# Sixteen mixed expert tiles of a mixture-of-experts layer, set at every sixth place instead of last

## Chip, cores and metric

One core of one Trainium2 chip. The metric is the device time of one execution in microseconds. Five engines run their own instruction queues in order: TensorE (PE; its weight loads are PEld), VectorE (DVE), ScalarE (ACT), GpSimd (POOL) and SyncE (SP), which here only issues transfers. They meet at semaphores.

## What is computed

Two residual blocks over x of shape 2 x 2048 x 256, fp32. The first is a causal linear attention with 16 heads. The second, where the change is, is a mixture of experts with a shared expert:

```
scores = softmax(xf @ Wg); weights, indices = top_k(scores, 4)      # 4096 tokens, 32 experts
for e in range(32):
    tok, w = tokens that chose e, and their weights                  # at most 2048 rows
    y[tok] += (silu(xf[tok] @ W1[e]) * (xf[tok] @ W3[e])) @ W2[e] * w
y + (silu(xf @ Ws1) * (xf @ Ws3)) @ Ws2
```

D is 256, an expert's hidden width 128, the shared expert's 256. There are 16384 pairs of token and expert.

## The kernel before, in words

**Stages.** Up to about 272 us attention and routing: each token's normalised row is scattered to its four experts' lists in DRAM (xs), 320 floats a row with its weights and destinations. Then a part of the shared expert. From 284 to 536 us the expert stage. After it, the rest of the shared expert, the sum of each token's four expert rows (read back from ys in DRAM), and the output.

**Tiles of the expert stage.** A table made on the chip cuts the experts' lists into half blocks of 64 rows. There are NJ = 144 tiles of 128 rows: NU = 128 uniform ones, both halves of one expert, and NM = 16 mixed ones, whose halves may belong to two experts. `column(j, h)` (lines 91 and 92) says at which place of the two table rows, `brow` (where the block lies) and `erow` (which expert), tile j finds its entry: 0 to 127 for uniform tiles, 128 + 2n + h for half h of the n-th mixed one. `mixed(j)` (line 88) is true from j = 128 on, so the mixed tiles come last.

**Order of the work.** It is written out in software-pipelined loops, `pipelined(NJ, 3, step)`: in its step i every engine does its pieces for the tiles i, i-1, i-2 and i-3, always in the same order on its queue.

- SP (lines 339 to 357) loads tile j into one of eight buffers of xg, once the output of tile j-8 is finished (`y_done`). A uniform tile is one transfer of 128 rows (L355), a mixed one two of 64 (L350), each after a register load of its address from `brow`. Until place 48 it also stores padding rows between the loads (L335).
- PE (from line 862): T, two transposes of tile i (L866); M1, the product with W1 and W3 of tile i-1 (L880: four matmul instructions; for a mixed tile L875 and L876, four each, on the two halves of the columns); G, the transpose of the gated result of tile i-2 (L885); M2, the product with W2 of tile i-3 (L895, two instructions; mixed: L892 and L893, two each).
- ACT (from line 585): the copy of the transposed tile i out of PSUM (L588), silu of tile i-1 (L592), then the output of tile i-3: the destination column (L605) and the scaled rows (L606). A mixed tile takes two register loads of expert numbers, two copies of destinations (L599) and one scaled copy for each half (L600, L601).
- DVE (from line 1197): the copy of G (L1202), the product of the gate (L1206), and for a mixed tile two copies of its second expert's weights to a fixed place in x2T_all, since the PE program has a register for one expert only: W1 and W3 (L1209) in the step before the tile's T, W2 (L1213) in the step of its T. There are four such places (`second`, line 213), so a copy waits for M2 of the mixed tile four mixed tiles back.
- POOL (line 456 on) scatters the finished rows to ys (L458), one transfer a tile.

Buffers between PE, ACT and DVE are double, so M1 of tile i-1 waits for the copy L588 of that tile, which stands on ACT's queue behind the output of tile i-5.

The lines on which the order of ACT's queue hangs:

```
def expert_step(tile_of):
    if (a := tile_of(0)) is not None:
        ...
        act.copy(xgT[:, a.b], (pT0, pQV)[a.b][:, 0:D].rearrange("p (g m) -> p g m", g=KC)).then_inc(S["xT_done"], 1)
    if (a := tile_of(1)) is not None:
        ...
        act.activation(sge[:, a.b, :], pS[a.b][:, 0:F], ACT.Silu).then_inc(S["sge_done"], 1)
    if (a := tile_of(3)) is not None:
        wait(act, S["y_ps"], a.t + 1)
        ...
```

Of the kernel before, what the change touches and what calls it, by code (L numbers as in the profile page):

```python
# [25 lines left out]
P = 128  # L26
# [23 lines left out]
def wait(eng, sem, count, most=None):  # L50
    if count > 0:
        eng.wait_ge(sem, count if most is None else min(count, most))


def build(nc, X, Wq, Wv, q_norm_w, v_norm_w, Wg, W1, W2, W3, Ws1, Ws2, Ws3, out):
# [13 lines left out]
    NM = E // 2  # L69
    NU = PAIRS // P  # L70
    NJ = NU + NM
    PADS_BY = 48
# [12 lines left out]
    NG = T // TG  # L85
    assert D == 256 and d == 16 and F == 128 and FS == 256 and E == 32

    def mixed(j):
        return j >= NU

    def column(j, h=0):
        return P + 2 * (j - NU) + h if mixed(j) else j

    def load_count(j):
        return sum(32 if mixed(i) else 16 for i in range(j % 8, j + 1, 8))

    assert NU == P

    ctx = ExitStack()
    with ctx:  # L100
# [6 lines left out]
        def sem(name):  # L107
            return ctx.enter_context(nc.semaphore(name))
# [102 lines left out]
        y = gsh[:].rearrange("p b f t -> p (b f t)").rearrange("p (b c) -> p b c", b=8)  # L211

        def second(j):
            n = (j - NU) % 4
            return x2T_all[:, n % 2, n // 2 * 3 * D:(n // 2 + 1) * 3 * D]

        def w13_second(j, k):
            return second(j)[:, k * 2 * F:(k + 1) * 2 * F]

        def w2_second(j):  # L220
            return second(j)[:, KC * 2 * F:KC * 2 * F + D]
# [61 lines left out]
        S = {n: sem(n) for n in names}  # L283
# [17 lines left out]
        def _(sp):  # L301
# [39 lines left out]
            for j in range(NJ):  # L341
                wait(sp, S["y_done"], j - 7)
                if j == PADS_BY:
                    sp.wait_ge(S["padded"], 16 * E)
                if mixed(j):
                    for h in range(2):
                        r = block_at[(2 * j + h) % 4]
                        sp.reg_load(r, brow[0:1, column(j, h):column(j, h) + 1])
                        at = nc.s_assert_within(sp.snap(r), 0, E * STR, skip_runtime_bounds_check_because="a half block of the table")
                        sp.dma_start(xg[h * HB:(h + 1) * HB, j % 8, :], xs[bass.ds(at, HB)]).then_inc(loaded[j % 8], 16)  # L350
                else:
                    r = block_at[j % 4]
                    sp.reg_load(r, brow[0:1, column(j):column(j) + 1])
                    at = nc.s_assert_within(sp.snap(r), 0, E * STR, skip_runtime_bounds_check_because="a block of the table")
                    sp.dma_start(xg[:, j % 8, :], xs[bass.ds(at, P)]).then_inc(loaded[j % 8], 16)  # L355
                if j < PADS_BY and j % 3 < 2:
                    store_pad(2 * (j // 3) + j % 3)
# [110 lines left out]
        def _(act):  # L468
# [110 lines left out]
            def expert_of(a, h=0):  # L579
                r = number[h][a.r4]  # L580
                act.reg_load(r, erow[0:1, column(a.t, h):column(a.t, h) + 1])
                return nc.s_assert_within(act.snap(r), 0, E - 1, skip_runtime_bounds_check_because="the table holds experts 0 .. E-1 only")
# [77 lines left out]
        def _(pe):  # L660
# [190 lines left out]
            def expert_of(a):  # L851
                return nc.s_assert_within(pe.snap(number[a.r4]), 0, E - 1, skip_runtime_bounds_check_because="the table holds experts 0 .. E-1 only")

            def w13_of(e, k):
                return w13[:, bass.ds(e, 1), k, :, :].rearrange("p a n f -> p (a n f)")

            def w2_of(e):
                return w2[:, bass.ds(e, 1), :].rearrange("p a c -> p (a c)")

            def expert_step(tile_of):  # L860
                if (a := tile_of(0)) is not None:
                    pe.reg_load(number[a.r4], erow[0:1, column(a.t):column(a.t) + 1])
                    pe.wait_ge(loaded[a.r8], load_count(a.t))
                    wait(pe, S["xT_done"], a.t - 1)
                    for g in range(KC):
                        last = pe.transpose((pT0, pQV)[a.b][:, g * P:(g + 1) * P], xg[:, a.r8, g * P:(g + 1) * P], ident[:])  # L866
                    last.then_inc(S["xT_ps"], 1)
                if (a := tile_of(1)) is not None:
                    e = expert_of(a)
                    wait(pe, S["xT_done"], a.t + 1)  # L870
                    wait(pe, S["ge_done"], a.t - 1)
                    if mixed(a.t):
                        pe.wait_ge(S["w13_staged"], a.t - NU + 1)
                        for k in range(KC):
                            pe.matmul(pS[a.b][0:HB, 0:2 * F], xgT[:, a.b, k, 0:HB], w13_of(e, k), start=(k == 0), stop=(k == KC - 1))  # L875
                            last = pe.matmul(pS[a.b][HB:P, 0:2 * F], xgT[:, a.b, k, HB:P], w13_second(a.t, k),  # L876
                                             start=(k == 0), stop=(k == KC - 1))
                    else:
                        for k in range(KC):
                            last = pe.matmul(pS[a.b][:, 0:2 * F], xgT[:, a.b, k, :], w13_of(e, k), start=(k == 0), stop=(k == KC - 1))  # L880
                    last.then_inc(S["hb_ps"], 1)
                if (a := tile_of(2)) is not None:
                    wait(pe, S["ge_done"], a.t + 1)
                    wait(pe, S["gT_done"], a.t - 1)
                    pe.transpose((pT1, pO)[a.b][:, 0:P], ge[:, a.b, :], ident[:]).then_inc(S["gT_ps"], 1)  # L885
                if (a := tile_of(3)) is not None:
                    e = expert_of(a)
                    wait(pe, S["gT_done"], a.t + 1)
                    wait(pe, S["y_done"], a.t - 1)
                    if mixed(a.t):  # L890
                        pe.wait_ge(S["w2_staged"], a.t - NU + 1)
                        pe.matmul(pS[2 + a.b][0:HB, 0:D], geT[:, a.b, 0:HB], w2_of(e), start=True, stop=True)  # L892
                        last = pe.matmul(pS[2 + a.b][HB:P, 0:D], geT[:, a.b, HB:P], w2_second(a.t), start=True, stop=True)  # L893
                    else:
                        last = pe.matmul(pS[2 + a.b][:, 0:D], geT[:, a.b, :], w2_of(e), start=True, stop=True)  # L895
                    last.then_inc(S["y_ps"], 1)
            pipelined(NJ, 3, expert_step)

            pe.wait_ge(S["y_done"], NJ)
# [10 lines left out]
        def _(dve):  # L910
# [278 lines left out]
            def second_of(j):  # L1189
                r = second_at[(j - NU) % 4]  # L1190
                dve.reg_load(r, erow[0:1, column(j, 1):column(j, 1) + 1])
                return nc.s_assert_within(dve.snap(r), 0, E - 1, skip_runtime_bounds_check_because="the table holds experts 0 .. E-1 only")
# [5 lines left out]
            def expert_step(tile_of):  # L1198
                if (a := tile_of(2)) is not None:
                    wait(dve, S["gT_ps"], a.t + 1)  # L1200
                    wait(dve, S["y_ps"], a.t - 1)
                    dve.tensor_copy(geT[:, a.b, :], (pT1, pO)[a.b][:, 0:P]).then_inc(S["gT_done"], 1)  # L1202
                if (a := tile_of(1)) is not None:
                    wait(dve, S["sge_done"], a.t + 1)
                    wait(dve, S["gT_ps"], a.t - 1)
                    dve.tensor_tensor(ge[:, a.b, :], sge[:, a.b, :], pS[a.b][:, F:2 * F], ALU.mult).then_inc(S["ge_done"], 1)  # L1206
                if (a := tile_of(-1)) is not None and mixed(a.t):
                    wait(dve, S["y_ps"], a.t - 3)
                    dve.tensor_copy(second(a.t)[:, 0:KC * 2 * F], w13[:, bass.ds(second_of(a.t), 1), :, :, :].rearrange("p a k n f -> p (a k n f)")  # L1209
                                    ).then_inc(S["w13_staged"], 1)  # L1210
                if (a := tile_of(0)) is not None and mixed(a.t):
                    wait(dve, S["y_ps"], a.t - 3)
                    dve.tensor_copy(w2_second(a.t), w2[:, bass.ds(second_of(a.t), 1), :].rearrange("p a c -> p (a c)")  # L1213
                                    ).then_inc(S["w2_staged"], 1)
            pipelined(NJ, 3, expert_step)

            for b in range(8):
# [85 lines left out]
```

## Time and profile before

| | |
|---|---|
| median of 3 runs | 599.47 us (597.23 to 599.49) |
| the profiled execution | 598.31 us, span of its trace 596.5 us |
| PE busy | 558.6 us, 94% of the span |
| PEld busy | 392.7 us, 66% |
| DVE busy | 367.2 us, 62% |
| ACT busy | 393.0 us, 66% |
| POOL busy | 358.5 us, 60% |
| mean granted TensorE clock | 0.982 of full speed |

PE's busy share is high in almost the whole span, but its matmuls are pipelined and their ends are modelled, so a busy PE may still be waiting a little. What a stage is bound by is to be read from its waits. Times in the rows below are microseconds from the start of the span, and durations in microseconds.

### The profile page before, as it was taken

What the parts mean: (1) busy time and instruction counts of PE and PEld (TensorE: products, weight loads), DVE (VectorE), ACT (ScalarE), POOL (GpSimd) and SP (SyncE); (2) the same over time, 40 slices, a digit from 0 to 9 for tenths busy, and PEclk for the clock granted to TensorE, in tenths of its full rate; (3) what the DMA queues carried; (4) which work ended last, traced back from release to release, by engine and by line L of the source; (5) the groups of instructions that cost most, each with busy time, mean ns of one, the idle gap of its engine ahead of it and who ended that gap; (6) DMA issues with size and microseconds to landing.
All of it is one profiled execution on the core that took longest, in us unless ns stands there. A gap on an engine that the chain in (4) does not pass through costs nothing.

```text
span 596.5 us, 16198 instructions
## 1 busy us (share of the span) xinstructions
PE 558.6 (94%) x4033; PEld 392.7 (66%) x4033; DVE 367.2 (62%) x1438; ACT 393.0 (66%) x1306; POOL 358.5 (60%) x409
## 2 busy tenths in 40 slices
PE   4599999999999998989999999999999999979996
PEld 2367666666666666536788888888888885434654
DVE  4678999999999898674233333333333335532786
ACT  2488989898989897430466666666666666872543
POOL 4113787877787777670255555555555564446992
PEclk9799999999999998989999999999999999998999
DMA  8996444454444454694367776665666654418998
GB/s 266 306 280 204 172 172 164 176 192 167 160 183 166 177 193 175 214 397 120 107 210 215 216 215 191 182 182 179 180 185 177 195 173 152 133 68 326 408 407 276
DMA packets 65288, 123.16 MB, mean 206 GB/s; under 512 B 10032, under 2 KB 44208, under 8 KB 65200
## 3 DMA queue, kind: packets, MB, share of 16 engines
q1 hardware_dynamic: 48032, 78.08, 41.4%
q0 software_dynamic: 13056, 39.86, 18.3%
q10 hardware_dynamic: 4112, 4.19, 2.1%
q8 instruction: 38, 0.62, 0.5%
q14 instruction: 50, 0.41, 0.2%
HBM read 58.49 MB, written 63.60 MB: 205 GB/s over the span
## 4 chain that ended last, share of the span: by engine, by line
PE 66%; POOL 10%; issue 8%; DVE 7%; ACT 5%; DMA 1%; ACTq 1%; SPq 0%; POOLq 0%; DVEq 0%
PE pS L880 18%; PE pS L895 9%; PE pS L673 7%; POOL xs L429 6%; PE pQV L787 5%; PE pO L808 3%; PE pS L713 3%; PE pQV L689 2%; POOL w L447 2%; PE pQV L866 2%; PE pT L866 2%; PE pO L689 2%; PE pO L770 2%; PE pT L753 1%; PE pO L885 1%
## 5 line engine op out<-in xcount | busy, mean ns | idle before, releaser
L458 POOL DMA_INDIRECT ys<-gsh,dst x144 | 138.1, 959 | 129.1 <-ACT gsh L606 106.8
L429 POOL DMA_INDIRECT xs<-xg,posi x128 | 124.4, 972 | 49.9 <-issue 25.5
L880 PE MATMUL pS<-w,after_a 128*128 x512 | 132.8, 382 | 0.2 <-ACT after_a L588 0.2
L880 PEld LDWEIGHTS pS<-w,after_a 128*128 128x128 f32 x512 | 87.2, 190 | 7.9 <-issue 0.4
L895 PE MATMUL pS<-w,after_a 128*128 x256 | 76.5, 380 | 0.0
L605 ACT CAST dst<-xg 128x1 int32 x128 | 24.5, 191 | 76.9 <-PE pS L895 75.2
L787 PE MATMUL pQV<-w 128*128 128x512 f32 x128 | 64.0, 624 | 0.5 <-ACT w L524 0.5
L1202 DVE COPY after_a<-pO 128x128 f32<-128x128 f32 x72 | 21.0, 292 | 68.6 <-PE pO L885 68.2
L1202 DVE COPY after_a<-pT 128x128 f32<-128x128 f32 x72 | 21.0, 292 | 67.7 <-PE pT L885 67.3
L606 ACT ACTIVATE gsh<-pS,xg 128x256 f32<-128x256 f32 x128 | 60.7, 475 | 0.2 <-issue 0.2
L673 PE MATMUL pS<-x2T_all,ws 128*128 128x512 f32 x112 | 52.1, 617 | 2.3 <-ACT gsh L601 2.3
L447 POOL TENSOR_SCALAR_AFFINE_SELECT w<-w 128x512 f32<-128x512 f32 x64 | 39.4, 641 | 23.9 <-ACT w L479 23.4
L1206 DVE TENSOR_TENSOR after_a<-after_a,pS 128x128 f32<-128x128 f32 x144 | 41.4, 287 | 14.5 <-ACT after_a L592 13.2
L895 PEld LDWEIGHTS pS<-w,after_a 128*128 128x128 f32 x256 | 38.8, 191 | 9.4
L463 POOL TENSOR_TENSOR w<-w 128x512 f32<-128x512 f32 x32 | 40.5, 1271 | 6.9 <-DMA w<-ys 6.7
L592 ACT ACTIVATE after_a<-pS 128x128 f32<-128x128 f32 x144 | 41.6, 289 | 2.7 <-PE pS L880 2.7
L978 DVE TENSOR_TENSOR w<-pS,tri 128x512 f32<-128x512 f32 x64 | 43.2, 679 | 0.0
L673 PEld LDWEIGHTS pS<-x2T_all,ws 128*128 128x128 f32 x112 | 22.0, 200 | 27.6 <-issue 24.0
L808 PE MATMUL pO<-w 128*32 128x128 f32 x1024 | 35.2, 279 | 4.8 <-POOL w L447 4.8
L479 ACT COPY w<-pS 128x512 f32<-128x512 f32 x64 | 37.5, 591 | 0.8 <-PE pS L713 0.7
L713 PE MATMUL pS<-w 32*128 32x256 f32 x512 | 37.5, 407 | 0.0
L541 ACT ACTIVATE w<-pT,mwq 128x128 f32<-128x128 f32 x128 | 36.8, 378 | 0.0
(197 smaller groups left out, 1180.6 us busy)
## 6 DMA issues: line engine op xcount, KB each, us to landing
xg<-xs SPq DMA_DIRECT2D x128, 160.0 KB
ys<-gsh SPq DMA_DIRECT2D x32, 512.0 KB
w<-ys SPq DMA_DIRECT2D x32, 512.0 KB, 15.5
w<-in_L_ffn_W ACTq DMA_DIRECT2D x1, 4096.0 KB, 20.6
out<-xall SPq DMA_DIRECT2D x32, 128.0 KB, 2.3
xall<-in_L_attn_X SPq DMA_DIRECT2D x1, 3072.0 KB, 14.3
xs<-padrow SPq DMA_DIRECT2D x32, 80.0 KB
xg<-xs SPq DMA_DIRECT2D x32, 80.0 KB
```

Of the source, the lines that this page charges most:

```text
L429: pool.indirect_dma_start(out=xs, out_offset=bass.IndirectOffsetOnAxis(ap=posi[:, a.r8, k:k + 1], axis=0), in_=xr[:, a.r8, :], in_offset=N ...
L447: pool.affine_select(out=v, in_=v, compare_op=ALU.is_ge, fill=0.0, base=0, pattern=[[0, 4], [1, P]], channel_multiplier=-1).then_inc(S["ma ...
L458: pool.indirect_dma_start(out=ys, out_offset=bass.IndirectOffsetOnAxis(ap=dst[:, j % 8:j % 8 + 1], axis=0), in_=y[:, j % 8, :], in_offset= ...
L606: act.activation(y[:, a.r8, :], pS[2 + a.b][:, 0:D], ACT.Copy, scale=xg[:, a.r8, bass.ds(e + D, 1)]).then_inc(S["y_done"], 1)
L673: last = pe.matmul(h_bank(g, m, n)[:], ws13[:, k, n, m * P:(m + 1) * P], x2T_all[:, k, g * TG:(g + 1) * TG], start=(k == 0), stop=(k == KC ...
L713: last = pe.matmul(pS[j][:, g * 256:(g + 1) * 256], xnT[32 * j:32 * j + 32, a.r3, g, :], qm[32 * j:32 * j + 32, :, g, :], start=(g == 0), ...
L787: last = pe.matmul(pQV[:], xnT[:, a.r3, k, :], wqv[:, k, :], start=(k == 0), stop=(k == KC - 1))
L808: last = pe.matmul(pO[32 * j:32 * j + 32, g * P:(g + 1) * P], vp[:, a.b, 4 * g + j, r:r + 2, :], s_sb[:, j, g, r, :], start=False, stop=(r ...
L880: last = pe.matmul(pS[a.b][:, 0:2 * F], xgT[:, a.b, k, :], w13_of(e, k), start=(k == 0), stop=(k == KC - 1))
L895: last = pe.matmul(pS[2 + a.b][:, 0:D], geT[:, a.b, :], w2_of(e), start=True, stop=True)
L978: dve.tensor_tensor(s_sb[:, j].rearrange("p g r l -> p (g r) l"), pS[j][:].rearrange("p (n l) -> p n l", l=P), tri[:].unsqueeze(1).to_broa ...
L1202: dve.tensor_copy(geT[:, a.b, :], (pT1, pO)[a.b][:, 0:P]).then_inc(S["gT_done"], 1)
```

## The change

`mixed(j)` is true at the 16 places 53, 59, 65, ... 143. The n-th mixed tile reads the same table entries as before; uniform tiles are counted without the mixed ones among them. The semaphore counts follow, the wait ahead of the weight copies too: it is now for the M2 of tile j-24, which again is four mixed tiles back. No instruction of any engine is added or dropped.

```diff
+    GAP = 6
+    FIRST = NJ - GAP * (NM - 1) - 1
+
     def mixed(j):
-        return j >= NU
+        return j >= FIRST and (j - FIRST) % GAP == 0
+
+    def mixed_before(j):
+        return max(0, (j - FIRST + GAP - 1) // GAP)
 
     def column(j, h=0):
-        return P + 2 * (j - NU) + h if mixed(j) else j
+        return P + 2 * mixed_before(j) + h if mixed(j) else j - mixed_before(j)
...
         def second(j):
-            n = (j - NU) % 4
+            n = mixed_before(j) % 4
...
-                        pe.wait_ge(S["w13_staged"], a.t - NU + 1)
+                        pe.wait_ge(S["w13_staged"], mixed_before(a.t) + 1)
...
-                        pe.wait_ge(S["w2_staged"], a.t - NU + 1)
+                        pe.wait_ge(S["w2_staged"], mixed_before(a.t) + 1)
...
                 if (a := tile_of(-1)) is not None and mixed(a.t):
-                    wait(dve, S["y_ps"], a.t - 3)
+                    wait(dve, S["y_ps"], a.t - 4 * GAP + 1)
...
                 if (a := tile_of(0)) is not None and mixed(a.t):
-                    wait(dve, S["y_ps"], a.t - 3)
+                    wait(dve, S["y_ps"], a.t - 4 * GAP + 1)
```

## Rows read from the trace of the kernel before

**Rows 1.** Busy time by stretch, uniform tiles: engines, clock, DMA share, GB/s.
```profile
285.00:493.00 208.00, 207.44 (x1139) 173.94 (x1139) 70.76 (x252) 130.73 (x503) 118.16 (x124) 1.00 0.63 186
```

**Rows 2.** Waits, 300 to 490 us: total, times, longest.
```profile
ACT dst L605 <- PE pS L895: 68.2, 113, 0.9
DVE after_a L1202 <- PE pO L885: 62.3, 58, 1.8
```

**Rows 3.** Timeline of one uniform step: start, duration, engine, line, what.
```profile
342.39 0.60 PE L895 MATMUL pS<-w,after_a 128*128 x2
...
342.82 0.38 PE L866 MATMUL pT<-ident,xg 128*128 128x128 f32 x2
...
343.04 1.03 PE L880 MATMUL pS<-w,after_a 128*128 x4
343.46 0.19 ACT L605 CAST dst<-xg 128x1 int32 x1 [0.63 <-PE pS L895]
343.58 0.47 ACT L606 ACTIVATE gsh<-pS,xg 128x256 f32<-128x256 f32 x1
...
343.95 0.36 ACT L588 COPY after_a<-pT 128x256 f32<-128x256 f32 x1
344.02 0.60 PE L895 MATMUL pS<-w,after_a 128*128 x2
...
344.67 1.03 PE L880 MATMUL pS<-w,after_a 128*128 x4
```

**Rows 4.** Timeline where the block of mixed tiles begins.
```profile
493.87 0.43 DVE L1209 COPY x2T_all<-w 128x512 f32 x1 [0.57 <-issue]
...
494.91 0.43 PE L875 MATMUL pS<-w,after_a 128*64 x1
...
496.09 0.60 PE L895 MATMUL pS<-w,after_a 128*128 x2
...
496.84 0.43 PE L875 MATMUL pS<-w,after_a 128*64 x1
```

**Rows 5.** Timeline from M2 of tile 128, the first mixed one.
```profile
500.04 0.43 PE L892 MATMUL pS<-w,after_a 128*64 x1
...
500.62 0.44 PE L866 MATMUL pT<-ident,xg 128*128 128x128 f32 x2
500.99 0.43 PE L875 MATMUL pS<-w,after_a 128*64 x1
...
501.52 0.39 ACT L599 CAST dst<-xg 64x1 int32 x2 [1.34 <-PE pS L893]
...
502.40 0.47 ACT L601 ACTIVATE gsh<-pS,xg 64x256 f32<-64x256 f32 x1
...
502.89 0.37 ACT L588 COPY after_a<-pT 128x256 f32<-128x256 f32 x1
...
503.41 0.42 PE L875 MATMUL pS<-w,after_a 128*64 x1
```

**Rows 6.** Timeline three mixed tiles later, ScalarE's last output copy.
```profile
509.33 0.47 ACT L601 ACTIVATE gsh<-pS,xg 64x256 f32<-64x256 f32 x1
```

**Rows 7.** Loads of tile 128 on SP's queue, and T(128).
```profile
489.56 1.51 SPq L350 DMA_DIRECT2D xg<-xs  x2
...
492.97 0.38 PE L866 MATMUL pT<-ident,xg 128*128 128x128 f32 x2
```

**Rows 8.** Timeline of the stage's end: M1(143), the gate path, the next stage's first product.
```profile
528.94 0.42 PE L875 MATMUL pS<-w,after_a 128*64 x1 [0.44 <-ACT after_a L588]
...
531.01 0.29 DVE L1206 TENSOR_TENSOR after_a<-after_a,pS 128x128 f32<-128x128 f32 x1 [0.40 <-ACT after_a L592]
...
531.72 0.29 DVE L1202 COPY after_a<-pO 128x128 f32<-128x128 f32 x1 [0.42 <-PE pO L885]
...
536.14 2.08 PE L673 MATMUL pS<-x2T_all,ws 128*128 128x512 f32 x2 [2.26 <-ACT gsh L601]
```

**Rows 9.** The chain of waits, 296 to 306 us: start, duration, what.
```profile
300.10 4.82 DMA xg<-xs
```

More of the change, by code:

```diff
@@ L86, in build @@
     assert D == 256 and d == 16 and F == 128 and FS == 256 and E == 32
+    GAP = 6
+    FIRST = NJ - GAP * (NM - 1) - 1
     def mixed(j):
-        return j >= NU
+        return j >= FIRST and (j - FIRST) % GAP == 0
+    def mixed_before(j):
+        return max(0, (j - FIRST + GAP - 1) // GAP)
     def column(j, h=0):
-        return P + 2 * (j - NU) + h if mixed(j) else j
+        return P + 2 * mixed_before(j) + h if mixed(j) else j - mixed_before(j)
     def load_count(j):
         return sum(32 if mixed(i) else 16 for i in range(j % 8, j + 1, 8))
-    assert NU == P
+    assert NU == P and FIRST >= PADS_BY and sum(mixed(j) for j in range(NJ)) == NM
     ctx = ExitStack()
```

## The prediction

> **What bounds the kernel now.** I read the granted clock and the busy share by stretch first: between 285 and 493 us, where the uniform tiles run, TensorE is busy 207.44 us of 208, at full clock [rows 1]. Its work is the price of a uniform tile. The waits of that stage say the rest: ScalarE waits for TensorE's second product ahead of nearly every output copy, 68.2 us in 113 times (0.60 us each), and VectorE waits 1.07 us for the transpose of the gate in each step [rows 2]. TensorE waits for nobody; the others have room.
>
> The timeline of one uniform step gives the pace and the two paths I need [rows 3]. I call T(j) the transposes of tile j, M1 its first product, G the transpose of the gate, M2 its second product, and y(j) ScalarE's output copies. In program order a TensorE step is T(j), M1(j-1), G(j-2), M2(j-3). M1 starts at 343.04 and 344.67: a step is 1.63 us. From an M2 (342.39) to the M1 two steps later in the queue (344.67) TensorE needs 2.28 us. Beside it, ScalarE begins y at 343.46, 1.07 us after that M2 started, and the copy of the transposed tile at 343.95, 1.56 us after; the M1 that reads this copy is the one at 344.67, 0.72 us later. This copy stands behind y on ScalarE's queue: M1(m+4) reads a copy that comes right after y(m). That is the place to watch.
>
> The mixed tiles now stand in one block, 492.97 (T(128)) to 536.14 (TensorE's first product after the stage) [rows 4, 7, 8]: 43.17 us. In it ScalarE sets the pace: its last output copy of a mixed tile starts at 502.40 and, three tiles later, at 509.33 [rows 5, 6], 2.31 us a tile, 0.68 over the uniform pace.
>
> **The change, part by part.** The 16 tiles, their instructions and bytes remain; only their neighbours change.
>
> 1) First product of a mixed tile. At the head of the block M2 was still uniform, so TensorE's own price shows: M1 starts at 494.91 and 496.84 [rows 4], a step of 1.93 against 1.63. Surcharge 0.30 us, on the path, as TensorE is the bound there.
>
> 2) Second product of a mixed tile, and its output. M2(128) begins at 500.04, the next T at 500.62 and the next M1 at 500.99 [rows 5]: 0.58 and 0.37 where the uniform rows have 0.43 and 0.22 [rows 3]; so 0.30 more of TensorE, and an unhindered M2(m)-to-M1(m+4) stretch of 2.28 + 0.30 = 2.58 us. ScalarE was waiting then (idle 1.34 us ahead of y(128)), as it will be ahead of every isolated mixed tile. It loads two expert numbers, then runs four instructions: its first starts at 501.52, the last at 502.40, and the copy for M1(132) only at 502.89, 2.85 us after M2(128) started. M1(132) follows at 503.41, 0.52 behind the copy's start. Path by ScalarE: 3.37 us. TensorE's need is 2.58, so it stands for 0.79 us. The uniform rows leave M1 0.72 - 0.52 = 0.20 us of room, no more. Whether the neighbour is mixed or not doesn't enter this path, since ScalarE starts it idle.
>
> 3) Does the delay go on? Counted from the start of M2(m), M1(m+4) comes at 3.37 and M1(m+5) a step later, at 5.00. ScalarE started the copy for M1(m+4) at 2.85. Even if its next step, a uniform one, took the full 1.63 with no idle time in it, the next copy would start at 4.48 and M1(m+5) could start 0.52 later, at 5.00. No second stall; and as ScalarE then has up to 0.60 us a step to gain [rows 2], it is back in time before the next mixed tile. Nothing TensorE has lost comes back, though: it is in order and busy all the time.
>
> So an isolated mixed tile costs 0.30 + 0.30 + 0.79 = 1.39 us over a uniform one, in place of 0.68.
>
> 4) VectorE's two weight copies per mixed tile. The first takes 0.43 us behind 0.57 us of issue [rows 4], 1.00 us in a step where VectorE idles 1.07 [rows 2]; the second falls into the next step and is shorter. Cost nothing, with 0.07 us of cover left; without that cover a copy would cost up to its 1.00 us. The wait for TensorE before it is now for a tile 24 back, long done.
>
> 5) SyncE's two half loads. The second half of tile 128 was issued at 489.56 and T(128) started on pace at 492.97 [rows 7], so a lead of 3.4 us was enough, in the same surroundings as the isolated tiles will have. Cost nothing; the high bound is in the rivals. Two such issues from 489.56 on took 1.51 us from the first's start to the second's end, so a pair with its register loads takes some 2.1 us of the queue where a step is 1.63: the uniform load behind it goes out some 0.5 us later, of a lead above 3.4. GpSimd's scatter, one a tile, is unchanged.
>
> 6) The end of the stage. Tile 143 is still mixed, but ScalarE comes to it without arrears. From M1(143) to the first product of the next stage it is 536.14 - 528.94 = 7.20 us now [rows 8]. After: M2(140) starts about 0.5 before M1(143) and M2(141) 1.18 after it [rows 4]; y(141) begins 1.07 after that M2 and ends 0.59 later [rows 3], at about 2.8. By then the gate path has passed (silu about 1.1 to 1.4, gate at 1.4, and its copy 0.71 later [rows 8], ended at 2.4). M2(143) waits for y(141): 3.0. y(143) begins 1.48 after its M2, its last part 0.88 later and takes 0.47 [rows 5]: 5.85, and the next product at 5.9.
>
> **The sum.** With the tiles spread, T(143) stands at 492.97 + 15 x 1.63 = 517.42, plus fifteen surcharges before it, 15 x 1.39 = 20.85, gives 538.27. M1(143) comes 1.63 + 0.09 later (no T stands between; 0.09 is the part of rows 4's surcharge that I put ahead of the product, an estimate), 539.99; the stage hands over 5.9 later, 545.9. Before it was 536.1: **+9.75 us**. Everything behind is untouched. The profiled execution took 598.31 us, so 608.1; the median of the three runs is 599.47, 1.2 above it, and I go in between the two bases: **608.5 us**, 1.5% slower.
>
> A rule speaks against this. The Trainium skill's page Perfetto Trace Analysis, section Optimization Strategy, says that where the most contended engine changes between regimes, interleaving them may improve performance. By that rule ScalarE's block would vanish into TensorE's stage; the first rival prices that as a mechanism of this kernel.
>
> **Rivals.**
> A, not slower: ScalarE's surplus is absorbed. It does have 0.60 us of idle per uniform step [rows 2], 3 us in five steps against 0.7 of surplus. If M1(m+4) had 0.99 us of room rather than 0.20, only TensorE's 0.60 per tile stays: T(143) at 517.42 + 9.0 = 526.4, handover at 534.0, so -2.1 us: 596.2 on the profiled base, 597 on the median. It decides at that room. Against it: double buffering of the tile copy allows one step, and rows 5 show a ScalarE that was idle and yet let TensorE stand, 0.19 us even where TensorE had mixed neighbours to work on (M1(131) at 500.99 and a step of 1.63 + 0.60 would give 503.22 for M1(132); it came at 503.41). The interleaving rule named above is this case, and the trace so far disagrees with it. Chance 0.08.
> B, faster: TensorE's surcharges, too, prove to be only the drain beside ScalarE's waits and vanish; handover at 525, -11 us, 588. The first two mixed steps, with ScalarE waiting, speak against it. Chance 0.03.
> C, slower still: the second half load lands late. One uniform load was followed from its issue for 4.82 us until TensorE could go on [rows 9]; were every mixed tile so, against its lead of 3.4, 1.4 x 16 = 22 us more, 630. Tile 128 speaks against. A part of it, or VectorE's missing cover, at a quarter of the tiles: 614. Chance 0.07.
> D, the stall is only half as long, because ScalarE's register loads are issued under the wait: 15 x 0.4 = 6 us less than the forecast's loss, +3.8 us, 602 to 603.5. Rows 5 show the loads behind the wait. Chance 0.10.
>
> **How the numbers follow.** The forecast has 0.72, and its own range is 605 to 611 (0.79 within 0.25 a tile, and the base within 1.2). To 8 in 10 it must reach partly into D and C: 603 to 612.5. A measurement of this kernel tells about 0.5% from no change, 3 us. Faster by over that: B, 0.03. Within it: A and a little of D, 0.10. Slower: 0.87.
>
> **What would show it.** In the profile after: M1 of the tile four behind a mixed one starts about 3.37 us after the mixed M2 and names ScalarE's tile copy as what it waited for, some 0.8 us, 15 times; TensorE's busy share in the expert stage falls from 100% to some 93 to 96; six steps take 11.2 us (6 x 1.63 + 1.39); no wait for the tile load; VectorE's gate copy still waits for TensorE everywhere; the stage ends near 546. Six steps of 10.4 us would be A; waits on the load, C. It is wrong if TensorE shows no wait at M1, or if these waits come to under 6 us in all.

## The result, and the profile after

The changed kernel takes 611.22 us (median of 10 runs, 608.82 to 614.3) against 599.09 us before (10 runs), a ratio of 1.0205 with a 95% interval of 1.0176 to 1.0234: 12 us slower, where 608.5 (603 to 612.5) was forecast. The profiled execution took 610.98 us with a span of 609.2, against 598.31 and 596.5. Of these 12.7 us the expert stage has 12.0: TensorE's first product behind it starts at 548.12 instead of 536.14 [rows 8]. The last mixed tile's first product and that one, in the timeline of the changed kernel:

```profile
542.25 0.43 PE L881 MATMUL pS<-w,after_a 128*64 x1
...
548.12 4.32 PE L679 MATMUL pS<-x2T_all,ws 128*128 128x512 f32 x6 [2.21 <-ACT gsh L607]
```

The busy time by stretch of the changed kernel, in the order of [rows 1]; the second stretch holds the mixed tiles:

```profile
285.00:369.00 84.00, 83.75 (x458) 70.01 (x458) 28.29 (x101) 51.82 (x201) 45.98 (x48) 1.00 0.65 195
369.00:545.00 176.00, 164.74 (x929) 120.97 (x927) 62.97 (x219) 110.89 (x403) 89.28 (x94) 1.00 0.51 154
```

Ahead of the first mixed tile TensorE is as full as before. From there on it is busy 93.6% of the time, at full clock. The waits from 300 to 545 us, as in [rows 2], say for what it stands:

```profile
ACT dst L611 <- PE pS L901: 67.7, 104, 1.1
...
PE pS L886 <- ACT after_a L594: 11.1, 15, 1.0
...
PEld pQV L872 <- DMA xg<-xs: 0.2, 1, 0.2
```

The second row is not there in the uniform stage of before: TensorE's first product (now L886) waits 15 times for ScalarE's tile copy (now L594), 0.74 us on average. The tile load is waited for once, 0.2 us.

One period of six tiles, in the timeline of the changed kernel, from one delayed product to the next. Line 881 is the mixed first product, 898 the mixed second one, 607 the last scaled copy of a mixed output:

```profile
436.87 1.13 PE L886 MATMUL pS<-w,after_a 128*128 x4 [0.70 <-ACT after_a L594]
...
438.59 1.03 PE L886 MATMUL pS<-w,after_a 128*128 x4
...
440.31 0.43 PE L881 MATMUL pS<-w,after_a 128*64 x1
...
442.14 1.03 PE L886 MATMUL pS<-w,after_a 128*128 x4
...
443.77 1.03 PE L886 MATMUL pS<-w,after_a 128*128 x4
...
444.64 0.27 PE L891 MATMUL pT<-ident,after_a 128*128 128x128 f32 x1
444.84 0.43 PE L898 MATMUL pS<-w,after_a 128*64 x1
...
445.42 0.44 PE L872 MATMUL pQV<-ident,xg 128*128 128x128 f32 x2
...
445.70 1.03 PE L886 MATMUL pS<-w,after_a 128*128 x4
...
447.20 0.47 ACT L607 ACTIVATE gsh<-pS,xg 64x256 f32<-64x256 f32 x1
447.69 0.37 ACT L594 COPY after_a<-pQV 128x256 f32<-128x256 f32 x1
...
448.20 1.13 PE L886 MATMUL pS<-w,after_a 128*128 x4 [0.71 <-ACT after_a L594]
```

Six steps take 11.33 us, 1.55 over six uniform steps of 1.63. M1, as in the prediction, is a tile's first product on TensorE, T its transposes, G the transpose of the gate and M2 its second product. The starts of M1 are 1.72, 1.72, 1.83, 1.63, 1.93 and 2.50 us apart, so over 1.63 the steps have 0.09, 0.09, 0.20, 0, 0.30 and 0.87. The mixed M2 starts at 444.84, ScalarE's tile copy at 447.69 (2.85 later), the product that needs it at 448.20 (3.36 later): the forecast path was 2.85 and 3.37.

### The profile page after: what moved, and what is told of

The parts are those of the page before. It is cut to its first block, busy times and chain, and to the rows that moved or that the text cites. A ratio compares the mean times of both kernels' runs of the same rounds, so it can differ in the third digit from the quotient of the medians.

```text
span 609.2 us, 16198 instructions
## 1 busy us (share of the span) xinstructions
PE 561.1 (92%) x4033; PEld 391.2 (64%) x4033; DVE 366.4 (60%) x1438; ACT 394.4 (65%) x1306; POOL 358.4 (59%) x409
## 4 chain that ended last, share of the span: by engine, by line
PE 68%; POOL 10%; issue 8%; DVE 7%; ACT 5%; ACTq 1%; DMA 1%; POOLq 0%; DVEq 0%
PE pS L886 18%; PE pS L901 8%; PE pS L679 7%; POOL xs L435 6%; PE pQV L793 5%; PE pO L814 3%; PE pS L719 3%; PE pS L881 3%; PE pQV L695 2%; POOL w L453 2%; PE pQV L872 2%; PE pO L695 2%; PE pT L872 2%; PE pT L891 2%; PE pO L776 2%
## 5 line engine op out<-in xcount | busy, mean ns | idle before, releaser
L886 PE MATMUL pS<-w,after_a 128*128 x512 | 134.0, 384 | 11.3 <-ACT after_a L594 11.3
L886 PEld LDWEIGHTS pS<-w,after_a 128*128 128x128 f32 x512 | 87.2, 190 | 22.3 <-issue 15.3
```

## The experiments

All times beside the kernel before, on the same chip. The ratios are of this to the kernel before. Where a run is set against the changed kernel's 611.22 us, the two medians come from different chips, on which the kernel before had medians between 598.2 and 599.2, so such a difference is good to about 1 us.

| run | us | ratio, 95% interval |
|---|---|---|
| tile copy first | 611.73 | 1.0231 (1.0191 to 1.0271) |
| expert numbers early | 601.48 | 1.005 (1.0023 to 1.0076) |
| one scaled copy | 602.65 | 1.0061 (1.0034 to 1.0089) |
| no weight copies on VectorE | 611.73 | 1.0203 (1.0159 to 1.0248) |
| numbers early, output split | 594.8 | 0.9942 (0.9916 to 0.9968) |
| kernel before, numbers early | 595.23 | 0.9944 (0.9922 to 0.9965) |
| every third place | 607.36 | 1.0149 (1.012 to 1.0177) |
| uniform products | 603.22 | 1.0099 (1.0066 to 1.0132) |
| every second place | 611.14 | 1.0195 (1.017 to 1.022) |
| every fourth place | 607.19 | 1.0134 (1.0109 to 1.0159) |
| kernel before, numbers early, output split | 595.08 | 0.993 (0.9907 to 0.9953) |

The theory: an isolated mixed tile finds ScalarE waiting, its output is long, the tile copy for M1(m+4) stands behind it, and TensorE waits for that copy. The rivals: another cause (loads, VectorE's copies, the shapes on TensorE) or ScalarE's load as such.

### Tile copy ahead of the mixed output

```diff
     def expert_step(tile_of):
         if (a := tile_of(0)) is not None:
             ...
             act.copy(xgT[:, a.b], ...)
+        if (a := tile_of(4)) is not None and mixed(a.t) and a.t < NJ - 1:
+            output(a)
...
-        if (a := tile_of(3)) is not None:
+        if (a := tile_of(3)) is not None and (not mixed(a.t) or a.t == NJ - 1):
             output(a)
```

> ScalarE copies the transposed tile m+4 before it writes the output of mixed tile m, not after. Theory (TensorE waits at M1(m+4) because that copy stands behind the long output): the 15 waits of 0.7 to 1.0 us at M1 go, and the slower first product after each. Some of it comes back as a wait at the transpose of the gate, since silu(m+3) now stands behind the output: about 0.2 us each. So 11 us less than the changed kernel, near 600 us (10 to 14 less). Rival (the wait has another cause, the tile load or VectorE's weight copies, and ScalarE's copy is only the last to come): within 2 us of the changed kernel's 611.

Measured: no gain at all, 611.73 us. By its number this is what the rival expected; by its trace it isn't the rival. The waits of this kernel from 369 to 545 us:

```profile
DVE after_a L1217 <- ACT after_a L616: 21.4, 18, 1.8
PEld pT L896 <- DVE after_a L1217: 14.1, 15, 1.4
...
PE pT L896 <- DVE after_a L1217: 8.1, 15, 1.0
```

M1 doesn't wait for the copy any more: those 15 waits are gone. In their place TensorE waits 15 times at the transpose of the gate (L896), for VectorE's gate, which waits for ScalarE's silu (L616), which now stands behind the long output. A typical place in the timeline:

```profile
409.81 0.43 PE L903 MATMUL pS<-w,after_a 128*64 x1
...
410.87 0.37 ACT L610 COPY after_a<-pQV 128x256 f32<-128x256 f32 x1 [0.71 <-PE pQV L877]
...
411.71 0.39 ACT L596 CAST dst<-xg 64x1 int32 x2 [0.47 <-issue]
...
412.30 1.03 PE L891 MATMUL pS<-w,after_a 128*128 x4
412.60 0.47 ACT L598 ACTIVATE gsh<-pS,xg 64x256 f32<-64x256 f32 x1
413.09 0.28 ACT L616 ACTIVATE after_a<-pS 128x128 f32<-128x128 f32 x1
...
413.74 0.33 PE L896 MATMUL pT<-ident,after_a 128*128 128x128 f32 x1 [0.42 <-DVE after_a L1217]
...
414.84 1.13 PE L891 MATMUL pS<-w,after_a 128*128 x4
...
416.66 0.43 PE L886 MATMUL pS<-w,after_a 128*64 x1
```

I had priced the silu's delay at 0.2 us by taking the output to start as early as in the changed kernel, 1.5 us after M2. But the register loads now wait behind the tile copy, which itself waits for T, and the output starts 1.90 us after M2 (409.81 to 411.71). The recorded waits sum to less than before, 8.1 us against 11.1, but the instructions right behind such a wait are slower too: the step with the wait and the one behind it take 2.54 and 1.82 us (412.30, 414.84, 416.66), 1.10 over two uniform ones, where the changed kernel has 2.50 and 1.72, 0.96 over. So the loss moved whole. The copy is thus one of two users of ScalarE that a long output makes late, and taking one from behind it shows nothing.

### Expert numbers loaded ahead of the wait

```diff
         if (a := tile_of(3)) is not None:
+            e = [expert_of(a, h) for h in range(2)] if mixed(a.t) else expert_of(a)
             wait(act, S["y_ps"], a.t + 1)
```

> ScalarE's register loads of expert numbers stand before the wait for the second product instead of behind it, in all tiles. Theory: the way from M2(m) to M1(m+4) over ScalarE shortens by two register loads, some 0.65 us, so the waits at M1 shrink from 0.7 to about 0.1 to 0.2 us and the kernel is 8 to 11 us faster than the changed one, near 601. Uniform tiles gain nothing, as TensorE sets their pace. Rival (the four output instructions alone make the wait): 3 us or less.

Measured: 601.48 us, 9.7 less than the changed kernel, as the theory said (8 to 11). The timeline:

```profile
398.80 0.43 PE L897 MATMUL pS<-w,after_a 128*64 x1
...
399.69 0.39 ACT L605 CAST dst<-xg 64x1 int32 x2 [0.62 <-PE pS L898]
...
401.07 0.37 ACT L594 COPY after_a<-pQV 128x256 f32<-128x256 f32 x1
...
401.58 1.13 PE L885 MATMUL pS<-w,after_a 128*128 x4
```

M2 to the tile copy is 2.27 us instead of 2.85, to M1 2.78 instead of 3.36. So the two register loads behind the wait were 0.58 us of the path, and of the 0.87 us that TensorE stood, 0.29 is left over its own 2.49.

### One scaled copy for a mixed output

```diff
-    act.activation(y[0:HB, a.r8, :], ..., scale=xg[0:HB, a.r8, bass.ds(e[0] + D, 1)])
-    act.activation(y[HB:P, a.r8, :], ..., scale=xg[HB:P, a.r8, bass.ds(e[1] + D, 1)]
+    act.activation(y[:, a.r8, :], ..., scale=xg[:, a.r8, bass.ds(e[0] + D, 1)]
                    ).then_inc(S["y_done"], 1)
```

> The output of a mixed tile is scaled by one instruction over all rows, with the first expert's weights; the second half's own weights are left out. Theory: the way over ScalarE is 0.47 us shorter, so each wait at M1 falls by 0.47 us, 15 x 0.47 = 7 us less than the changed kernel, near 604. Rival (ScalarE's total load, not its place, matters): the same 0.47 x 16 = 7.5; this run tells only whether the wait follows ScalarE's output at all; if it doesn't, within 2 us.

Measured: 602.65 us, 8.6 less, a little over the 7 expected. Of TensorE's waits at M1, 2.3 us in 8 times are left. The wait follows the length of the output, over two different ways to shorten it.

### VectorE's weight copies left out

```diff
-    if (a := tile_of(-1)) is not None and mixed(a.t):
+    if False:
...
-    pe.wait_ge(S["w13_staged"], mixed_before(a.t) + 1)
```

> VectorE's two copies of the second expert's weights and the waits for them are left out; TensorE multiplies the second halves by what lies in that place. Theory: the copies are hidden, so within 2 us of the changed kernel (611), and the waits at M1 stay 15 times 0.7 us or more. Rival (the cover of 0.07 us was too thin, and the copies make part of the loss): 2 to 6 us faster.

Measured: 611.73 us, and `PE pS L885 <- ACT after_a L594` is still 11.2 us in 15 times. The copies are hidden, as forecast. (No run here has a single load for each mixed tile; that the loads cost nothing rests on the wait rows above.)

### Numbers early, and the output split

```diff
+        if (a := tile_of(4)) is not None and mixed(a.t) and a.t < NJ - 1:
+            second_half(a)          # the scaled copy of rows 64 to 127, and y_done
         if (a := tile_of(3)) is not None:
+            e = [expert_of(a, h) for h in range(2)] if mixed(a.t) else expert_of(a)
             wait(act, S["y_ps"], a.t + 1)
```

> The changed kernel with the register loads of expert numbers ahead of the wait, and the last scaled copy of a mixed tile (0.47 us) set behind the next step's tile copy and silu, so that neither the tile copy nor the silu stands behind more than half a mixed output. Theory: no wait of TensorE is left, neither at M1 nor at the transpose of the gate; a mixed tile costs TensorE's own 0.6 us over a uniform one (six steps 10.4 us), 14 us less than the changed kernel at the most, 597 to 598 us, equal to the kernel before or a little under it. Rival (order on ScalarE only moves the wait, as in the run with the tile copy first): above 602 us, with waits of TensorE that sum to 4 us or more.

Measured: 594.8 us, 16 less than the changed kernel where 14 at the most was expected, and 0.6% under the kernel before. In the two traces the next stage begins 16.2 us earlier: 14.6 us are gained between the first mixed M1 and the last, 1.1 lie ahead of the first mixed tile, where the two kernels' TensorE programs are the same, and 0.4 behind the last. Of TensorE's waits for ScalarE and VectorE in the stage one is left, 0.5 us for the gate. The timeline around a mixed M2 (L906):

```profile
396.05 0.43 PE L906 MATMUL pS<-w,after_a 128*64 x1
...
397.34 0.47 ACT L614 ACTIVATE gsh<-pS,xg 64x256 f32<-64x256 f32 x1
397.71 0.35 ACT L600 COPY after_a<-pQV 128x256 f32<-128x256 f32 x1
...
398.27 0.47 ACT L593 ACTIVATE gsh<-pS,xg 64x256 f32<-64x256 f32 x1
...
398.53 1.03 PE L894 MATMUL pS<-w,after_a 128*128 x4
```

Tile copy and silu stand between the two halves; M2 to M1 takes 2.48 us, TensorE's own time, and M1 is back at 1.03 instead of 1.13. This is the run that settles the cause: with both users of ScalarE freed, the whole stall goes. It also ends the rival that ScalarE's load as such makes the loss: no instruction of ScalarE is left out here, and its busy time is 401.5 us against the changed kernel's 394.4.

### The kernel before with the same edits

> The kernel before (block at the end) with the register loads ahead of the wait. Theory: in the block ScalarE's cycle of 2.31 us falls by up to 0.3 us, and then TensorE's own 2.2 us a tile set the pace, so only 0.07 to 0.1 us a tile are gained, 1 to 2 us in all with the end of the stage: 597 us. Rival (ScalarE's instructions alone make the 2.31): no change.

> The same two edits of ScalarE's order as in the run that split the output, on the kernel before, with its block of mixed tiles at the end. Theory: in the block TensorE's own 2.2 us a tile are now the limit, with early register loads alone as with the split output, so the same as those two runs, 594 to 596 us. Then spreading the tiles gives nothing by itself once ScalarE is out of the way. Rival (spreading hides something that a block can't): 2 us or more slower than the spread version's 594.8.

Measured: 595.23 and 595.08 us, both in the range of the spread version's 594.8. The first was expected at 597, with 1 to 2 us gained; it gained 3. With early numbers the block's cycle falls from 2.31 to 2.22 us, and ScalarE has begun to wait for TensorE in it:

```profile
508.45 0.37 ACT L588 COPY after_a<-pQV 128x256 f32<-128x256 f32 x1
...
509.30 0.39 ACT L599 CAST dst<-xg 64x1 int32 x2 [0.29 <-PE pS L892]
...
510.68 0.37 ACT L588 COPY after_a<-pT 128x256 f32<-128x256 f32 x1
```

So ScalarE's limit cost only some 0.09 us a tile in the block. In the traces M1(128) to M1(143) takes 32.33 us instead of 34.03, and M1(143) to the next stage 6.40 instead of 7.20. These 1.7 and 0.8 us, with 0.4 ahead of the block, are the 2.9 us by which the stage ends earlier. With ScalarE out of the way the two orders take the same time.

### Distance three, two and four

```diff
-    GAP = 6
+    GAP = 3
```

> The changed kernel with a mixed tile at every third place (99 to 144) instead of every sixth. Theory: the loss is a fixed sum for each isolated tile, as ScalarE starts each mixed output idle: the same 611 us within 3, 15 waits of TensorE of 0.7 us or more. Rival (ScalarE makes good its arrears over the uniform tiles between, so distance counts): 4 us or more slower than with six, for it has half the steps to do so; or nearer to the block's time, if closeness helps.

(The places are 98 to 143.) Measured: 607.36 us, just outside the theory's range and by its number nearer to the block's time, as the rival's second half has it. The waits are there (14 times, 6.1 us), but most are 0.4 us long, not 0.7. The timeline, with two delayed products 6.15 us apart, 1.26 over three steps of 1.63:

```profile
462.88 0.43 PE L898 MATMUL pS<-w,after_a 128*64 x1
...
463.83 0.43 PE L881 MATMUL pS<-w,after_a 128*64 x1
...
465.73 0.37 ACT L594 COPY after_a<-pT 128x256 f32<-128x256 f32 x1
...
466.24 1.13 PE L886 MATMUL pS<-w,after_a 128*128 x4 [0.41 <-ACT after_a L594]
...
472.39 0.91 PE L886 MATMUL pS<-w,after_a 128*128 x3 [0.41 <-ACT after_a L594]
```

The path over ScalarE is what it was: 462.88 to 465.73 is 2.85 us, to M1 3.36. What changed is TensorE's work beside it: the next mixed tile's longer first product, 463.83, falls inside the stretch, and costs nothing there. A fixed path hides what else is put beside it. From that I expected distances 2 and 4 to lose again what 3 gains:

> The changed kernel with a mixed tile at every second place (113 to 143). At every third place the kernel was 4 us faster than at every sixth. Theory: only at distance 3 does a mixed tile's own first product (0.30 us longer) fall between the mixed M2(m) and M1(m+4), where TensorE waits for ScalarE in any case, and so costs nothing. At distance 2 it stands outside that stretch: 15 waits of 0.7 us as at distance 6, and 611 us within 2.5. Rival (the closer the tiles, the smaller the loss): 605 us or less.

> The changed kernel with a mixed tile at every fourth place (83 to 143). Theory: as at distance 2 and 6, the mixed first product stands outside the stretch in which TensorE waits: waits of 0.7 us, 611 us within 2.5. Rival (the closer the tiles, the smaller the loss): 608.5, between distance 3 (607.4) and distance 6 (611).

Measured: 611.14 us at distance 2, as expected, and 607.19 at distance 4, which misses. Closeness is not the order (2 is as slow as 6), so that rival falls; but my account of which products are hidden was incomplete. At distance 4 the product that waits is itself a mixed one:

```profile
481.21 1.03 PE L886 MATMUL pS<-w,after_a 128*128 x4
...
483.71 0.42 PE L881 MATMUL pS<-w,after_a 128*64 x1 [0.71 <-ACT after_a L594]
...
485.54 1.03 PE L886 MATMUL pS<-w,after_a 128*128 x4
```

From there to the next M1 is 1.83 us, what a mixed product costs with no wait ahead of it (440.31 to 442.14 above). The 0.09 ahead of a mixed product and the 0.09 by which a uniform product after a wait is slower are both missing: 1.37 us a tile instead of 1.55, 2.7 us in 15. The traces bear this out. The product behind the stage, at distance 4 and at distance 2:

```profile
545.07 7.13 PE L679 MATMUL pS<-x2T_all,ws 128*128 128x512 f32 x16 [2.21 <-ACT gsh L607]
```

```profile
549.17 3.42 PE L679 MATMUL pS<-x2T_all,ws 128*128 128x512 f32 x4 [2.21 <-ACT gsh L607]
```

At distance 4 it comes 3.05 us earlier than the changed kernel's 548.12, of which 0.2 was there at M1(52), ahead of any mixed tile. At distance 2 the product that waits is a mixed one as well, yet two things take the gain away. Between M2 and the first output copy some 0.1 to 0.2 us more pass (waits of up to 1.1 us), which brings a tile to about 1.5; why is open. And the end of the stage, from M1(143) on, takes 7.33 us instead of 5.87. At distance 3 this end takes 7.17, so a part of what its hidden products save is lost there too. At both distances tile 140 or 141 is mixed, so a long output stands right ahead of the last tiles; that this makes the longer end is my reading and has no run of its own.

### Uniform products on TensorE

```diff
-    pe.matmul(pS[a.b][0:HB, 0:2 * F], xgT[:, a.b, k, 0:HB], w13_of(e, k), ...)
-    last = pe.matmul(pS[a.b][HB:P, 0:2 * F], xgT[:, a.b, k, HB:P], w13_second(a.t, k), ...)
+    last = pe.matmul(pS[a.b][:, 0:2 * F], xgT[:, a.b, k, :], w13_of(e, k), ...)
```

> TensorE does a mixed tile's two products in the shape of a uniform tile, with the first expert's weights; the second expert's products are left out. VectorE's and ScalarE's work stays. Theory: the surcharge at M1 (0.30 us) goes, and the way over ScalarE begins 0.12 us earlier behind a shorter M2, while TensorE still waits, now for about 1.0 us a tile: 6 to 8 us less than the changed kernel, near 604. Rival (the shapes cost nothing where TensorE waits anyway): 2 us or less.

Measured: 603.22 us, 8.0 less, and TensorE's wait at M1 grows to 13.1 us in 15 times. The six steps between two such waits take 10.87 us instead of 11.33. The part of the shapes that lies before the mixed M2's end is paid: 0.29 for the first product, 0.09 ahead of M2 and 0.07 by which the path from M2 to M1 over ScalarE is shorter (3.29 us). What TensorE saves beside that path only turns work into waiting.

## The prediction, point by point

**The first product** (0.30 forecast): 0.29, the sum of 0.09 and 0.20 in the steps of 1.72 and 1.83. Right.

**The path from M2(m) to M1(m+4)** (3.37 us, 1.09 over the uniform 2.28): 3.36 in the typical period. Right within 0.01. How it is divided was a little off: TensorE alone needs 2.49, not 2.58, since the T after M2 is followed by a uniform product after 0.28 and not 0.37 [rows 5], so it waits 0.87 us; the total is the same. Runs that shorten the path (early numbers, one scaled copy) shorten the time by it, and the split removes it.

**The sum was short**, and this is where the prediction has its miss: 1.39 us a tile was forecast, 1.55 measured. Two terms were put at nothing. First, I counted the mixed M2 from its own start, and what stands ahead of it is 0.09 longer: the gate's transpose at 444.64 and M2 at 444.84 are 0.20 apart, where a uniform pair has 0.11. The head of the block would have shown that (0.26, from 499.78 to 500.04). Second, the first product after the wait takes 1.13 us instead of 1.03. That too was to be seen in the kernel before, at the first product of the stage:

```profile
285.49 1.13 PE L880 MATMUL pS<-w,after_a 128*128 x4 [0.22 <-ACT after_a L588]
```

Fifteen times the difference is 2.4. Beside these, tiles 53 and 65 have waits of 0.92 and 0.99 instead of 0.70, 0.5 us together. At tile 65 ScalarE's first output copy comes 1.76 us after M2 instead of 1.47; at tile 53 its second one comes 0.40 after the first instead of 0.20; why is open. M1(143) came at 542.25 against the forecast's 539.99, only 2.3 late, because the changed kernel was 0.76 ahead at M1(52), with the same work up to there. The changed kernel and the kernel before, M1(52):

```profile
370.08 1.03 PE L886 MATMUL pS<-w,after_a 128*128 x4
```

```profile
370.84 1.03 PE L880 MATMUL pS<-w,after_a 128*128 x4
```

So the terms were 3.0 us short, and 0.76 of luck hid a part of it. The measured 611.22 lies in the range of 603 to 612.5, but just above the forecast's own 605 to 611.

**No second stall:** right in the trace; the starts of M1 after 436.87 have no wait until 448.20.

**VectorE's copies and the loads at nothing:** right, by the run without copies for the first, by the wait rows for the second.

**The end of the stage:** 5.9 us forecast from M1(143) to the next stage's first product, 548.12 - 542.25 = 5.87 measured.

**Rival A**, ScalarE's surplus absorbed, needed another order on ScalarE, as the run with the split output has; a deeper buffer between copy and product might do it too, and has no run here. The Trainium skill's Perfetto Trace Analysis, section Optimization Strategy, says that interleaving stages which different engines bind may improve performance. In this order of ScalarE's queue the runs disagree (1.0205); with ScalarE's part of it repaired they neither gain nor lose by it (594.8 against 595.08 to 595.23). What interleaving could have won in the block was only 0.09 us a tile, since TensorE's own mixed tile takes 2.22 of the 2.31. **Rival B** (TensorE's surcharges hidden) is false at distance 6: with uniform products six steps are 0.46 us shorter. Only at distance 3, where a mixed first product falls beside ScalarE's path, does its 0.29 vanish. **Rival C** (late loads) has one wait of 0.2 us. **Rival D** (register loads under the wait) is false of the changed kernel and true of the one with early numbers, at 9.7 us.

## What to carry to other kernels

Before spreading slow items among fast ones, don't compare the engines' averages: take the one instruction of the neighbouring item that stands behind the slow one on its queue, and hold its new start against when its reader needs it. Here ScalarE idled 0.60 us a step, and 0.20 us of room decided. When such a wait is found, look for every user behind the long piece: moving one moved the wait whole, splitting the piece and loading its registers ahead of the wait removed it, and made either order of the tiles 0.6 to 0.7% faster than the kernel before.

## What was not expected of the hardware

ScalarE's register loads run ahead of its queue. In the chain of waits of the changed kernel, the load for the next tile's output (L587) runs before the last scaled copy of the mixed tile has started (401.87), and ahead of the tile copy that the program puts before it:

```profile
401.70 0.28 ACTq L587
...
402.36 0.38 ACT after_a L594
```

So behind a late ScalarE a uniform output starts 0.31 us after the silu (402.63 to 402.94) and pays no register load; only an output that ScalarE is waiting for pays it. I take this as the reason why an isolated tile pays both loads on the path, as the run with early numbers shows; no run tests it by itself. And a TensorE product that starts after a wait takes 1.13 instead of 1.03 us for its four instructions, at full granted clock, whether the recorded wait is 0.22 us (at 285.49 above), 0.41 (at distance 3) or 0.70 to 0.99.
